# Landing buffers of the weight stream: six in place of four, in a fused Mamba2 and feed-forward block

## The diff under test

`raw` has six buffers of 2 KB a partition in place of four, with six semaphores for landing. Slice n goes to buffer n mod 6 and waits for the lower part of slice n - 6. At the start four slices are still issued first; the fifth and sixth come where they came before, after the second batch's input.

```diff
-RAW, SW, XPB, MB, YB = 4, 4, 3, 3, 3
+RAW, SW, XPB, MB, YB = 6, 4, 3, 3, 3
...
-            for n in range(RAW):
+            for n in range(4):
                 load_slice()
```

## What the kernel has to compute

```python
x = x + layernorm(mamba2(layernorm(x)))
x = x + layernorm(ffn(layernorm(x)))

def mamba2(h):                                   # 8 groups of 16 heads of 64 channels
    gate, xBC, dt = split(h @ in_proj_w.T)
    x, B, C = split(silu(causal_conv4(xBC) + conv_b))
    dt = clip(softplus(dt + dt_bias)); cs = cumsum(dt * A) within chunks of 128 tokens
    scores = (C @ B.T) * tril(exp(cs[l] - cs[s]))
    y = scores @ (x * dt) + exp(cs) * (C @ state) + x * D       # state carried over 4 chunks
    yg = y * silu(gate)
    return group_rms_norm(yg) * norm_w @ out_proj_w.T
def ffn(h):                                      # 1376 hidden, each linear with a rank-16 LoRA
    return lin2(silu(lin1(h)) * lin3(h))
```

## Where the time went without the edit

| What | Value |
| --- | --- |
| Profiled execution, time | 1958.33 us |
| Its span | 1956.5 us |
| TensorE matmul busy | 1835.0 us (94%) |
| VectorE, ScalarE, GpSimd busy | 69%, 66%, 40% |
| Mean granted clock of TensorE | 0.977 of full speed |
| Share of the chain: TensorE, ScalarE, DMA | 70%, 13%, 4% |
| TensorE busy from 180 to 400 us | 214.88 of 220.00 us |
| TensorE busy from 1060 to 1600 us | 528.76 of 540.00 us |
| Idle time at reading `raw` that a DMA of `w_stream` ended | 51.2 us, 12 times |
| ScalarE's wait for a slice between 785 and 830 us | 6.1 us, once |

### Profiler output for the unedited kernel

The page is one execution under the profiler, slowest core; times in us unless marked ns, Lnnn a source line. Parts: engine busy times, 40 slices in busy tenths (PEclk is TensorE's granted clock), DMA queues, the critical chain, the costliest instruction groups (busy, mean ns, idle before and its releaser), DMA issues.

```text
span 1956.5 us, 28006 instructions
## 1 busy us (share of the span) xinstructions
PE 1835.0 (94%) x9936; PEld 1481.5 (76%) x9936; DVE 1359.2 (69%) x2124; ACT 1301.0 (66%) x2528; POOL 783.8 (40%) x632
## 2 busy tenths in 40 slices
PE   6788999999999999999999999999999989899897
PEld 5566788878887888787878787878788867687685
DVE  5478778777778778787878777868786867532312
ACT  4677868676768676767677677868777774333332
POOL 3132434343434343344434343434344433445452
PEclk8899999999999999999999999999999999899999
DMA  4334533352435242524262435242534352133342
GB/s 137 123 95 141 142 114 106 108 133 97 122 106 156 92 127 97 164 87 133 87 167 94 125 95 136 85 135 85 164 95 130 89 183 76 28 97 97 119 119 70
DMA packets 134249, 222.95 MB, mean 114 GB/s; under 512 B 11616, under 2 KB 65632, under 8 KB 125664
## 3 DMA queue, kind: packets, MB, share of 16 engines
q1 hardware_dynamic: 134112, 221.17, 37.2%
HBM read 215.88 MB, written 5.24 MB: 113 GB/s over the span
## 4 chain that ended last, share of the span: by engine, by line
PE 70%; ACT 13%; DVE 6%; issue 4%; DMA 4%; POOL 2%; SPq 0%; POOLq 0%; DVEq 0%; ACTq 0%
PE bank L1249 18%; PE bank L1251 18%; PE bank L1250 18%; PE bank L1306 4%; ACT pm L646 4%; PE bank L1316 4%; DMA raw<-w_stream 4%; PE bank L1288 2%; PE bank L1298 2%; ACT sw_h L578 1%; ACT sg L676 1%; POOL yT_l L487 1%; ACT L632 1%; POOL sw_l L449 1%; DVE bank L914 1%
## 5 line engine op out<-in xcount | busy, mean ns | idle before, releaser
L449 POOL TENSOR_TENSOR sw_l<-raw,sw_h 128x512 fp32r<-128x512 f32 x334 | 433.3, 1303 | 847.4 <-ACT sw_h L578 847.2
L1249 PE MATMUL bank<-xT_h,sw_h 128*128 128x512 f32 x1336 | 549.3, 411 | 7.5 <-DVE x_ch L945 3.9
L1251 PE MATMUL bank<-xT_l,sw_h 128*128 128x512 f32 x1336 | 525.7, 393 | 0.0
L1250 PE MATMUL bank<-xT_h,sw_l 128*128 128x512 f32 x1336 | 525.4, 393 | 0.0
L857 DVE SCALAR_TENSOR_TENSOR x_ch<-bank,cpar,x_ch 128x511 f32<-128x511 f32 (+2 forms) x384 | 287.0, 748 | 116.3 <-ACT x_ch L627 107.2
L646 ACT ACTIVATE pm<-pm,gs 128x128 f32<-128x128 f32 x1024 | 320.2, 394 | 0.0
L1249 PEld LDWEIGHTS bank<-xT_h,sw_h 128*128 128x128 f32 x1336 | 254.3, 190 | 71.4 <-issue 17.6
L1250 PEld LDWEIGHTS bank<-xT_h,sw_l 128*128 128x128 f32 x1336 | 254.6, 191 | 56.8 <-issue 7.5
L1251 PEld LDWEIGHTS bank<-xT_l,sw_h 128*128 128x128 f32 x1336 | 253.8, 190 | 55.4
L1249 PE MATMUL bank<-wo_h,yT_h 128*128 128x512 f32 x600 | 242.2, 404 | 13.0 <-POOL yT_l L487 13.0
L1251 PE MATMUL bank<-wo_l,yT_h 128*128 128x512 f32 x600 | 236.0, 393 | 0.0
(11 more groups left out here) (116 smaller groups left out, 2547.2 us busy)
## 6 DMA issues: line engine op xcount, KB each, us to landing
raw<-w_stream SPq DMA_DIRECT2D x352, 256.0 KB, 3.4
pm<-css SPq DMA_DIRECT2D x64, 1024.0 KB, 4.8
ebc<-ecs SPq DMA_DIRECT2D x96, 256.0 KB, 4.7
raw<-f_stream SPq DMA_DIRECT2D x92, 256.0 KB, 2.8
acc<-x_in SPq DMA_DIRECT2D x8, 256.0 KB, 4.7
gsd<-acc SPq DMA_DIRECT2D x2, 1024.0 KB, 4.9
gs<-gsd SPq DMA_DIRECT2D x16, 128.0 KB, 2.9
x_ch<-x_in SPq DMA_DIRECT2D x8, 256.0 KB, 6.0
```

The costliest lines, as they stand in the source:

```text
L449: pool.tensor_tensor(sw_l[:, d, :], src, sw_h[:, d, :].bitcast(fp32), ALU.subtract).then_inc(s_lo, 1)
L1249: pe.matmul(to, lh, rh, start=first, stop=False)
L1250: pe.matmul(to, ll, rh, start=False, stop=False)
L1251: return pe.matmul(to, lh, rl, start=False, stop=last)
```

## Expected

TensorE was taken to set the time through most of the run, so only its idle time could return: 22 us of at most 33.8 us (24.5 plus 9.3), giving 1932 us, range 1920 to 1948.

## Timing with the edit

New time over old: 0.9829, so faster.

With six landing buffers the kernel takes 1919.85 us, against 1954.2 us before: 34.35 us less, a ratio of 0.9829 with a 95% interval from 0.9809 to 0.9848. The profiled execution has a span of 1920.0 us, against 1956.5 us.

A forecast was written before the change was run, and what follows sets the result against it.

The forecast's parts named there:

- Where the time comes from: TensorE's idle time, partly from output-projection slices in every second step's weight stream; the feed-forward part should gain nothing.
- Two more buffers let the queue run two slices ahead: SyncE's queue: decays, and the slice behind them, leave about 4.5 us earlier with up to two slices ahead.
- The slice then comes 1 to 2 us late: At ScalarE: a slice that was 6.1 us late comes 1 to 2 us late, which the engines' slack should hide.
- The chain carries 8.14 us: Stall at 800 us: the chain carries 8.14 us for the slice behind decays and growth factors; ScalarE waits 6.1 us.
- The late issue of the decays: Stall at 800 us: products free the decay buffer at 785.4 us, but the queue issues the decays only at 794.85 us.
- The size: TensorE's waits after the stalls, growth factors 24.5 us and state 9.3 us, 33.8 us at most; 22 us taken as gained.
- The rival: Landing of slices: later by what they were issued earlier, stall same or slightly larger, 1955 us; within 0.2% given 0.11.

## Afterwards

### Why the forecast of a gain held, and why it was too small

The forecast was 1932 us, 22 us less than before, in a range from 1920 to 1948 us. Measured were 1919.85 us, 34.35 us less, just past the fast end of the range.

The cause of the measured gain is one race in every second step: a weight slice has to land before ScalarE wants it. With four buffers it is issued 2.5 us ahead of need (its lead), behind 1 MB of decays (of a chunk's scores) and 0.5 MB of growth factors (for the carried state), and lands 8.6 us after its issue (its landing). These are the numbers at 800 us. Six buffers issue it 7.8 us ahead. It still takes 8.4 us, ScalarE waits 0.62 us in place of 6.14 us, and over the whole run that gives 34.35 us (ratio 0.9829). That landing against lead is the race is shown from both sides: with four buffers and the growth factors issued a chunk earlier, the lead stayed at 2.5 us, the landing fell to 4.1 us and the time to 1920.64 us, the same ratio within the intervals.

Point by point:

- *Where the time comes from: the weight stream, in every second step, and not from the feed-forward part.* Right. The share of DMA in the chain fell from 4% to 1%, and the feed-forward roundings take 216.8 us before and 217.6 us after.
- *Two more buffers let the queue run two slices ahead, some 4.5 us.* Right: the decays left 5.1 us earlier against the products that free their buffer, the slice behind them 5.2 us earlier.
- *The slice then comes 1 to 2 us late, which slack hides.* Right in kind: 0.62 us. That there is slack is shown by five buffers, where ScalarE waited 1.47 us at this place, TensorE none, and the kernel took 1923.36 us.
- *The chain carries 8.14 us for the slice behind the decays.* Misread by one place. That wait in the chain is for the next slice, issued at 800.40 us; the one that ScalarE waited 6.14 us for was issued at 799.24 us. They land within 0.7 us of each other, so the argument stands.
- *The late issue of the decays as a link of the stall.* Wrong as a cause. With six buffers and the decays held back until some 8.1 us after their buffer was free (9.4 us before, 4.3 us with six buffers alone) the kernel took 1920.17 us, no more than without the hold. The decays and growth factors matter as traffic ahead of a slice, not by their own lateness.
- *The size: 22 us of at most 33.8 us, the sum of TensorE's waits for the growth factors (24.5 us) and for the state (9.3 us).* The term that was mis-sized. These two waits gave 24.5 - 3.3 + 9.3 - 8.4 = 22.1 us, close to the forecast by luck: no row gave the 22 us, and the state's waits hardly moved. All idle time fell by 27.3 us, since a stall also ends in waits put down to other lines (0.70 us for the next products in the stall at 812 us). And the busy time fell by 9.2 us, which no list of waits holds: after some of the stalls the matmuls ran at a lower clock. In the stretch of 219 matmuls at 800 us the stall cost 3.53 us of idle time and 1.90 us of slower matmuls (sixteen products took 1.97 us after the idle time, and 1.09 us with six buffers); the four stalls after which the clock was down gave back 8.3 us of busy time in all. The sum of waits was no upper bound.
- *The rival: slices in flight beside decays and growth factors land later by what they were issued earlier.* The median landing of all loads into the landing buffers did rise, from 3.0 to 4.0 us, but the slice that mattered landed in 8.4 us, as before in 8.6 us, with 5.3 us more lead. The lead wasn't eaten up.

What the order of issues can do by itself has a limit that one run showed: with four buffers and both loads moved two slices forward in the queue, the kernel took 1945.23 us. Another slice then stood behind them and landed after 7.6 us, and TensorE had a new wait of 8.4 us in the last such step. How much each of the two took of the gain was not separated.

### What to carry to other kernels

A ring is deep enough when a slice is issued earlier than it takes to land at the worst place of the queue, less what the engines' slack hides (some 1.5 us here), and that landing is read where the big transfers pass, not from the median. Two cures work, a deeper ring or a big transfer moved away from the place where the lead is short; moved by only two slices here, it caught another one. The Trainium skill, "Perfetto Trace Analysis", section "Optimization Strategy", reads a gap that repeats on the busiest engine as a possible lack of buffers; here more buffers closed the gap, and so did one transfer issued earlier with no buffer added (1920.64 us), so the gap alone doesn't say which. And a wait of TensorE can cost more than its length: four of the seven stalls here were followed by matmuls at the lower clock.

### What the runs showed of the hardware

A transfer's landing time depends on what the queue issued before it, even 4.4 us before. A load of 256 KB into a landing buffer takes a median of 3.0 us in the kernel before. The slice of the stall at 800 us takes 8.6 us there behind decays and growth factors, but 4.1 us behind the decays alone with the same gap, in the kernel with four buffers whose growth factors leave a chunk earlier. The Trainium skill, "DMA: Bandwidth & Descriptors", section "Queues, rings and completion order", says that each DMA engine takes the descriptors of a queue in their order; these landings agree: before, decays, growth factors and slice land at 804.8, 807.4 and 807.9 us. Bytes ahead are not all: the decays themselves landed 9.9 us after their issue there, and 5.0 us with six buffers and the decays held back, ahead of the same loads. What makes the difference stays open.

The 0.5 MB of growth factors seem to weigh more than their bytes. Two stretches of the kernel before, while the decays pass (795.1 to 797 us) and when the growth factors do (800.2 to 801.5 us):

```profile
DMA packets 281, 0.56 MB, mean 292 GB/s; under 512 B 31, under 2 KB 31, under 8 KB 274
```

```profile
DMA packets 307, 0.29 MB, mean 224 GB/s; under 512 B 8, under 2 KB 289, under 8 KB 289
```

The DMA engines are about as busy in both (88.2% and 86.3%), but most packets of the second are under 2 KB, and they move 224 GB/s in place of 292 GB/s. That the growth factors are these packets was read from their place in the queue and their rows of 512 bytes, and not tried by itself.
